# POOL's row fetches written out, with the index columns read in place

**Profile.** How to read it: one execution, slowest core, us unless ns; L and a number is a source line. 1 busy time by engine, 2 the same in 40 slices (tenths; PEclk the granted TensorE clock), 3 DMA queues, 4 the chain that set the end, 5 groups by cost and what they waited for, 6 DMA issues and landing times. The chain is left out here.

```text
span 2631.8 us, 39619 instructions
## 1 busy us (share of the span) xinstructions
PE 1987.8 (76%) x7874; PEld 1191.0 (45%) x7875; DVE 1423.0 (54%) x3379; ACT 831.4 (32%) x2050; POOL 882.6 (34%) x989
## 2 busy tenths in 40 slices
PE   5570089596698798976579999999996697634683
PEld 2220033253354443443258888888885353322341
DVE  5764477364200466851267777777775473310554
ACT  0210034200210102641167777777774002101000
POOL 0287065174000465620043333333330000066571
PEclk9795599798799899988789999999998798855796
DMA  1110365265200475633144444444441650010462
GB/s 51 58 40 7 104 190 172 70 181 159 114 0 3 146 207 154 197 77 128 61 140 139 140 142 137 138 142 142 142 141 52 225 187 0 32 25 6 126 173 72
DMA packets 137100, 290.92 MB, mean 111 GB/s; under 512 B 43594, under 2 KB 51376, under 8 KB 136397
## 3 DMA queue, kind: packets, MB, share of 16 engines
q0 software_dynamic: 60352, 183.84, 24.9%
q1 hardware_dynamic: 73644, 102.70, 12.0%
q10 hardware_dynamic: 3040, 3.65, 0.5%
HBM read 249.82 MB, written 40.20 MB: 110 GB/s over the span
## 5 line engine op out<-in xcount | busy, mean ns | idle before, releaser
L1018 PE MATMUL psum<-gb,oh 128*128 128x512 f32 x504 | 286.3, 659 | 0.0
L713 POOL COPY idx<-srcI 128x6 int32 (+1 forms) x84 | 20.8, 248 | 756.0 <-POOLq L221 319.2
L1541 ACT ACTIVATE units<-psum,bkvc,gkvc 128x128 f32<-128x128 f32 x672 | 239.6, 445 | 0.8 <-PE psum L1495 0.8
L1428 POOL DMA_INDIRECT qg<-d_tq,idx x84 | 79.3, 945 | 347.9 <-DVE lg L1601 346.6
L720 POOL DMA_INDIRECT gb<-d_ts,idx x168 | 159.8, 951 | 66.8 <-issue 40.2
L995 DVE TENSOR_TENSOR gb<-gb,wt 128x512 f32<-128x512 f32 x252 | 172.6, 685 | 0.1
L1297 PE MATMUL psum<-msgs,marks 128*128 128x512 f32 x336 | 167.7, 623 | 5.1 <-DVE msgs L1258 4.1
L993 DVE TENSOR_SCALAR oh<-lane,dloc 128x128 f32<-128x128 f32 x252 | 74.8, 297 | 175.8 <-PE psum L1018 71.5
L1015 PEld LDWEIGHTS psum<-wt,oh 128*128 128x128 f32 x504 | 93.3, 197 | 135.2 <-issue 133.9
L1533 ACT ACTIVATE hid<-hid,nb,rs 128x512 f32<-128x512 f32 x168 | 128.0, 809 | 53.1 <-DVE nb L1580 53.1
L1214 ACT ACTIVATE msgs<-t,srt 128x128 f32<-128x128 f32 x252 | 78.2, 388 | 200.1 <-DVE t L1242 192.7
(11 more groups left out here) (323 smaller groups left out, 4372.5 us busy)
## 6 DMA issues: line engine op xcount, KB each, us to landing
d_vd<-vout SPq DMA_DIRECT2D x84, 256.0 KB, 2.5
gb<-d_vd SPq DMA_DIRECT2D x21, 1024.0 KB, 5.5
W<-in_L_gnn_W SPq DMA_DIRECT2D x2, 4096.0 KB, 19.9
spread<-d_dlocd SPq DMA_DIRECT2D x6, 896.0 KB, 4.2
h3r<-d_h3d SPq DMA_DIRECT2D x84, 64.0 KB, 3.3
Wqkv<-in_L_gnn_Wqkv SPq DMA_DIRECT2D x1, 3072.0 KB
d_h3d<-h SPq DMA_DIRECT2D x21, 128.0 KB
gb<-d_ts,idx POOLq DMA_INDIRECT x168, 4.0
```

The source lines that it names most:

```text
L1018: pe.matmul(e.acc[:, bass.ds(blk * D, D)], e.oh[:, u, :], e.gb2[:, u, :], start=False, stop=True, skip_group_check=True).then_inc(used, 1)
L1541: i = a.activation(e.units[:, (4 * k + c) * P:(4 * k + c + 1) * P], e.ps[3 + k][:, c * P:(c + 1) * P], ACT.Relu, scale=e.gkvc[:, 4 * k + c ...
```

**Timings so far.**

| | us |
|---|---|
| measured, median of 3 runs | 2634.63 (2633.57 to 2638.52) |
| profiled execution, span | 2631.8 |
| busy: PE, DVE, POOL, ACT | 1987.8, 1423.0, 882.6, 831.4 |

**Computes.**

```python
# layer 0, and layer 3 likewise with its own logits
logits = einsum('ehd,ehd->eh', q[src], k[dst])
sa = softmax of (logits + dist_attn + path_attn) over the edges of one dst
agg = segment_sum(v[src] * sa[:, :, None], dst)
# layer 1: x0, x1 are linear maps of the nodes, w1..w4 come from a small MLP of the edge's fields
s0, s1 = x0[sender], x1[sender]
p1 = w1 * s0 * y0;  p2 = (w2 * s0)[:, :, None] * y1[:, None, :]
p3 = w3[:, :, None] * s1 * y0[:, None, :];  p4 = w4 * einsum('eum,em->eu', s1, y1) / SQRT3
msg0, msg1 = segment_sum(concat([p1, p4]), receiver), segment_sum(concat([p2, p3]), receiver)
# layer 2
kv_in = concat([h[src], edge_feat]);  k, v = mlp(kv_in), mlp(kv_in)
logits = sum(q[dst] * k, -1) / sqrt(HEAD)
# layer 3
e = leaky_relu(e_src[src] + e_dst[dst], 0.2) * (1 + et_emb[edge_type]) * edge_weight
```

**Change tried.**

`gather_loop` is replaced by `gather_rows`: a Python loop writes out the 84 fetches of a stage, each with its own constant wait, and the offset is a column of the whole index array. The three fetches for each tile of layer 2 are written out in the same way. The copies into `idx`, their semaphore and the buffer go.

```diff
@@ -698,30 +698,16 @@
             sp.wait_ge(io, 32)
 
 
-def gather_loop(g, e, name, fetches, free, got, extra=None, ring=RING, K=1):
-
-
-
-    cols = e.sem(f"{name}_cols")
-    F, S = len(fetches), IS
-
-    def turn(it):
-        for half in range(2):
-            first = it * (2 * S) + half * S
-            hold(g, (free, first * K - S * K))
-            for k, (index, table, buf) in enumerate(fetches):
-                g.tensor_copy(e.idx[:, k, half, :], index[:, bass.ds(first, S)]).then_inc(cols, 1)
-            hold(g, (cols, it * (2 * F) + (half + 1) * F))
-            for j in range(S):
-                u = (half * S + j) % ring
-
-                hold(g, (free, first * K + (j + 1 - ring) * K))
-                for k, (index, table, buf) in enumerate(fetches):
-                    g.indirect_dma_start(buf[:, u, :], None, table[:, :],
-                                         bass.IndirectOffsetOnAxis(ap=e.idx[:, k, half, j:j + 1], axis=0)).then_inc(got[k][u], 16)
-                if extra:
-                    extra(g, first + j, u)
-    turns(g, NT // (2 * S), turn)
+def gather_rows(g, fetches, free, got):
+
+
+    for t in range(NT):
+        u = t % RING
+        if t >= RING:
+            g.wait_ge(free, t + 1 - RING)
+        for k, (index, table, buf) in enumerate(fetches):
+            g.indirect_dma_start(buf[:, u, :], None, table[:, :],
+                                 bass.IndirectOffsetOnAxis(ap=index[:, t:t + 1], axis=0)).then_inc(got[k][u], 16)
 
 
 class RingRows:
@@ -796,7 +782,7 @@
         def _(g):
-            gather_loop(g, e, "a0", [(e.srcI, e.tq, e.gb0)], multiplied, [got.sems])
+            gather_rows(g, [(e.srcI, e.tq, e.gb0)], multiplied, [got.sems])
...
@@ -957,7 +943,7 @@
-                gather_loop(g, e, name, [(e.srcI, table, e.gb0)], msg, [got.sems])
+                gather_rows(g, [(e.srcI, table, e.gb0)], msg, [got.sems])
...
@@ -1193,7 +1179,7 @@
-            gather_loop(g, e, name, [(e.srcI, e.ts, e.gb0)], d2 if second else msg, [got.sems])
+            gather_rows(g, [(e.srcI, e.ts, e.gb0)], d2 if second else msg, [got.sems])
...
@@ -1614,7 +1585,7 @@
-            gather_loop(g, e, "a3", [(e.srcI, e.tes, e.sg)], added, [got.sems])
+            gather_rows(g, [(e.srcI, e.tes, e.sg)], added, [got.sems])
...
@@ -1792,7 +1763,6 @@
-        e.idx = sb("idx", [P, 3, 2, IS], I32)
@@ -1390,9 +1376,9 @@
     egot = e.landed()
     vst = [e.sem(f"{name}_vst{r}") for r in range(2)]
     rst = [e.sem(f"{name}_rst{u}") for u in range(U)]
-    (ta, eac, eal, m1, added, st, vare, sdr, norm, xnr, tx, rl, high, low, m2k, m2v, vo, lgr, rt, rc, cols) = (
+    (ta, eac, eal, m1, added, st, vare, sdr, norm, xnr, tx, rl, high, low, m2k, m2v, vo, lgr, rt, rc) = (
         e.sem(f"{name}_{f}") for f in ("ta", "eac", "eal", "m1", "added", "steps", "vare", "sd", "norm", "xn", "tx",
-                                       "relu", "high", "low", "m2k", "m2v", "vout", "logits", "rowt", "rowc", "cols"))
+                                       "relu", "high", "low", "m2k", "m2v", "vout", "logits", "rowt", "rowc"))
     M1 = e.psum[:, 512:1536]
     LN = 5
     PR = 3
@@ -1422,40 +1408,25 @@
     with nc.Block() as block:
         @block.gpsimd
         def _(g):
-            def queries(half, j, n):
-
-                hold(g, (lgr, n * PR + (1 - U) * PR))
-                g.indirect_dma_start(e.qg[:, (half * IS + j - LAG) % U, :], None, e.tq2[:, :],
-                                     bass.IndirectOffsetOnAxis(ap=e.idx[:, 1, half, j:j + 1], axis=0)
-                                     ).then_inc(got[1][(half * IS + j - LAG) % U], 16)
-
-            def turn(it):
-                for half in range(2):
-                    first = it * (2 * IS) + half * IS
-                    at_start = isinstance(it, int) and half == 0
-                    skip = LAG if at_start else 0
-
-                    hold(g, (added, first - IS), (lgr, (first - IS - LAG) * PR))
-                    g.tensor_copy(e.idx[:, 0, half, :], e.srcI[:, bass.ds(first, IS)]).then_inc(cols, 1)
-                    g.tensor_copy(e.idx[:, 1, half, skip:IS], e.dstI[:, bass.ds(first + (skip - LAG), IS - skip)]).then_inc(cols, 1)
-                    g.tensor_copy(e.idx[:, 2, half, :], e.idI[:, bass.ds(first, IS)]).then_inc(cols, 1)
-                    hold(g, (cols, it * 6 + (half + 1) * 3))
-                    for j in range(IS):
-                        u = (half * IS + j) % U
-                        hold(g, (added, first + (j + 1 - U)))
-                        g.indirect_dma_start(e.ea[:, u, :], None, e.attributes,
-                                             bass.IndirectOffsetOnAxis(ap=e.idx[:, 2, half, j:j + 1], axis=0)).then_inc(egot[u], 16)
-                        g.indirect_dma_start(e.gkv[:, u, :], None, e.tkv[:, :],
-                                             bass.IndirectOffsetOnAxis(ap=e.idx[:, 0, half, j:j + 1], axis=0)).then_inc(got[0][u], 16)
-                        if j >= skip:
-                            queries(half, j, first + (j - LAG))
-            turns(g, NT // (2 * IS), turn)
-
-            hold(g, (lgr, (NT - IS - LAG) * PR))
-            g.tensor_copy(e.idx[:, 1, 0, 0:LAG], e.dstI[:, NT - LAG:NT]).then_inc(cols, 1)
-            hold(g, (cols, NT // IS * 3 + 1))
-            for j in range(LAG):
-                queries(0, j, NT - LAG + j)
+            def queries(n):
+
+                if n >= U:
+                    g.wait_ge(lgr, (n + 1 - U) * PR)
+                g.indirect_dma_start(e.qg[:, n % U, :], None, e.tq2[:, :],
+                                     bass.IndirectOffsetOnAxis(ap=e.dstI[:, n:n + 1], axis=0)).then_inc(got[1][n % U], 16)
+
+            for t in range(NT):
+                u = t % U
+                if t >= U:
+                    g.wait_ge(added, t + 1 - U)
+                g.indirect_dma_start(e.ea[:, u, :], None, e.attributes,
+                                     bass.IndirectOffsetOnAxis(ap=e.idI[:, t:t + 1], axis=0)).then_inc(egot[u], 16)
+                g.indirect_dma_start(e.gkv[:, u, :], None, e.tkv[:, :],
+                                     bass.IndirectOffsetOnAxis(ap=e.srcI[:, t:t + 1], axis=0)).then_inc(got[0][u], 16)
+                if t >= LAG:
+                    queries(t - LAG)
+            for n in range(NT - LAG, NT):
+                queries(n)
 
         @block.sync
         def _(sp):
```

**Estimate beforehand.** POOL's fetches were taken to limit the last layer's logits and nearly limit the two weighted sums with gathered rows. Gains of 10.8 + 14 + 4 = 29 us give 2606 us, range 2594 to 2622 us.

**Outcome.** The edit saved 1.2% of the run time.

The kernel took 2603.83 us (median of 4 runs, 2600.55 to 2606.39) against 2634.10 us before (4 runs). The ratio is 0.9882, with a 95% interval of 0.9867 to 0.9896, so the change is worth some 30 us.

What follows compares the result with a forecast made beforehand.

Steps and rivals of the forecast that it cites:

- the last layer's logits: In the last layer's logits, limited by POOL, dropping the copies gives back 0.77 us in each of 14 batches, 10.8 us.
- the two weighted sums: In the two nearly POOL-bound weighted sums with gathered rows, TensorE follows closely, so only 7 us each comes through, 14 us.
- an earlier first fetch: In layer 1's two passes, the first logits and layer 2's edges, only a stage's first copy counts: about 1 us each, 4 us.
- 0.77 us: Per batch of six POOL fetches, removing the index copy saves 0.20 + 0.87 - 0.30 = 0.77 us.
- the 0.30 us gaps stay: Between two POOL fetches 0.30 us stays, since the old addresses are constant too and only waits came from a register.
- The stall on a long straight-line program: POOL pauses 13.7 us fetching the program in each of three POOL-limited stages, 41 us, ending at 2647 us; slower 0.07.

**Why the prediction was right, and which of its reasons was not.**

The prediction was 2606 us, 2594 to 2622; the kernel took 2603.83 us against 2634.10 us.

**The main cause.** Before the change, in three stages (the logits of the last layer and the two weighted sums with gathered rows) the stream of POOL's fetches set or nearly set the time. In each batch of six fetches the old kernel copied six index columns on POOL and then stood at a wait for that copy, with an empty instruction and a second wait between it and the next fetch: 0.87 us from copy to fetch. The change takes away this stop, 14 times in a stage. The number that shows it: with loop, register waits, empty instructions, copies and layer 2's old code all kept, and the copy issued half a batch early so that the wait is already met, the kernel took 2603.49 us, as much as the change brings. With the fetches written out but the copy, the blocking wait and the empty instructions kept, it took 2627.94 us, against 2634.30 us for the old kernel beside it.

The sum was nearer than its terms. It forecast a gain of 29 us as 10.8 us for the last layer's logits, 14 us for the two weighted sums and 4 us for an earlier first fetch in the other stages. The two profiles differ by 33.0 us (the medians of the runs by 30.3), 11.0, 20.4 and 1.6 us in these places. That one term was 6 us too small and another 2 us too large is luck in the total.

**The last layer's logits, 10.8 us: right.** The prediction took 0.20 us of copy and 0.87 us of gap for each batch, put 0.30 us in their place, and got 0.77 us fourteen times. The stretch from this stage's first fetch to the next stage's shrank by 11.0 us, and the fetches follow each other at 1.25 us throughout. The stage is still POOL's: VectorE waits 95.3 us for rows.

**What the 0.77 us are: the step that was wrong.** The prediction put the whole 0.77 us that a batch gives back down to the copy, and noted the waits' register values only to say that the 0.30 us gaps stay, as if the form of a wait were free. Written out with copies and plain waits, the gap from copy to fetch was 0.27 us and the kernel took 2608.29 us; with the empty instruction put behind each wait the gap was 0.81 us and the kernel took 2627.94 us. So of 0.77 us, 0.87 - 0.81 = 0.06 us go with the loop and its register values, 0.81 - 0.27 = 0.54 us with the empty instructions at a wait that blocks, and 0.17 us with the copy and the plain wait. This term came out right since the change removes all three at once. The trace says what the 0.54 us are. An empty instruction takes only 17 ns, but it carries the wait in place of the fetch, and POOL's queue takes some 0.5 us to pass a fetch on: of three empty instructions in a row, two without a fetch between them stand 0.1 us apart, and the third, behind the fetch, 0.5 us later. While another fetch runs, for 0.94 us, this is hidden; behind a wait that has just blocked it is not. No run tried the loop with the waits placed on the fetches, which would test this by itself.

The Trainium skill, Perfetto Trace Analysis, section "DMA Instruction — SWDGE (GPSIMD)", says that POOL's sequencer decodes such a DMA instruction and pushes it into a wait queue, where the semaphores are awaited, before it goes to the cores that write the descriptors. By that, a fetch that carries its own wait is already decoded when the copy ends. The trace agrees as far as it goes: 0.27 us with the wait on the fetch, 0.75 us with the wait held ahead of it in the old kernel's first turn, whose waits have constant values too.

The 2627.94 us are 6.4 us less than the old kernel's, and 0.06 us in 14 batches of three stages make 2.5 us of that; the rest stays open.

**The two weighted sums, 7 us each: right in kind, too small.** The stretches shrank by 9.7 and 10.7 us. The prediction let the stream of fetches gain 10.8 us in each and TensorE keep back part of it. The stream gained more, 14.7 and 18.3 us from first to last fetch, also because the fetches themselves became shorter (means of 1028 and 1071 ns before, 1011 and 1010 ns after), and TensorE kept back 5.0 and 7.6 us of that. It is what limits these stages now: VectorE waits for no rows there, and 33.0 and 34.2 us for TensorE's sums where it waited 18.5 and 18.3 us before. The size is uncertain by some us, because there is one profile of each kernel and the fetches of the last layer's sums varied with unchanged code: their mean was 1071 ns in the profile before and 1026 ns in a run that kept the loop in this stage, 84 x 0.045 = 3.8 us.

**An earlier first fetch, 1 us in each of the other stages: not there.** In the first logits the first fetch starts at 328.66 us instead of 328.90, although the copy at 327.87 is gone, and VectorE's last product at 470.7 instead of 471.2. All stretches outside the three stages give 1.6 us together. A kernel with only those other stages written out took 2629.64 us, 6.5 us less than before, but its profile has the difference mostly in stretches whose code was the same; what it is stays open.

**The stall on a long straight-line program: did not come.** The prediction feared pauses like the one of 13.7 us in the scatter of records. The longest gap of the kind "issue" between written-out fetches of the six stages is 0.3 us, and the scatter, whose code is the same, has its pause of 13.7 us in both kernels.

**What to carry to other kernels.**

A helper that puts an empty instruction behind every wait cost nothing here while the wait was already met when POOL came to it, and about half a microsecond each time POOL really stood there ahead of a fetch: look in the timeline for the gap after the producer, not for the producer's own 0.2 us. Before unrolling a loop to get rid of it, issue the small producer half a batch early into a buffer with more parts; here that kept the loop and gave the same 30 us. And when a sum of gaps predicts a gain, say for each gap which instruction it belongs to, because one edit often removes several.

**What was not expected of the hardware.**

- A copy that stands between two indirect fetches, and that nothing waits for at once, costs POOL about 0.09 us and not its 0.20 us: 0.20 + 0.16 us from fetch to fetch, where 0.30 us lie between them anyway, and 0.97 instead of 0.94 us for the fetch behind it.
- An empty instruction with a wait takes POOL's queue 17 ns, but a fetch some 0.5 us, ahead of the 0.94 us for which POOL is busy with it: the records of two empty instructions lie 0.1 us apart without a fetch between them, and 0.5 us with one.
- The 0.30 us between two indirect fetches did not change with constant or register waits, with or without an empty instruction.
- In the weighted sums single fetches took up to 1.48 us, where those of the logits of the last layer took at most 0.95 us in the changed kernel. In the former VectorE multiplies two operands from SBUF (`gb<-gb,wt`, 684 ns each), in the latter it is busy 12 of 117 us. The Trainium skill, GPSIMD Engine Reference, section "Specifications", names POOL's SBUF interfaces as shared with VectorE, with contention from instructions with two SBUF inputs; the trace agrees as far as that, with means of 1011 ns for the first weighted sums and 946 ns for the first logits, whose product reads one operand from PSUM. No run here tried it alone.
